# Output row in four column tiles, dense features by DMA into free rows of z, ids laid out by partition

**Trace summary.** The page is one execution under the profiler, slowest core; times in us unless marked ns, Lnnn a source line. Parts: engine busy times, 40 slices in busy tenths (PEclk is TensorE's granted clock), DMA queues, the critical chain, the costliest instruction groups (busy, mean ns, idle before and its releaser), DMA issues.

```text
span 666.2 us, 13967 instructions
## 1 busy us (share of the span) xinstructions
PE 645.2 (97%) x6232; PEld 186.4 (28%) x6232; DVE 525.5 (79%) x500; ACT 113.5 (17%) x129; POOL 437.3 (66%) x456
## 2 busy tenths in 40 slices
PE   4897999999999999999999999999999999999998
PEld 1333333333222222222222222222222222222243
DVE  6996899999889888787878787878887878788600
ACT  3203554535010011001101011011010110110101
POOL 5777777777777777777777777777777777600000
PEclk9899999999999999999999999999999999999999
DMA  8952120111041111111011101011110111000000
GB/s 230 305 122 54 45 45 13 14 14 15 14 155 15 15 14 15 15 14 15 14 14 15 15 14 15 14 15 15 14 15 15 15 15 14 13 1 1 2 1 0
DMA packets 23909, 22.73 MB, mean 34 GB/s; under 512 B 8165, under 2 KB 22213, under 8 KB 23689
## 3 DMA queue, kind: packets, MB, share of 16 engines
q0 software_dynamic: 14528, 7.70, 8.4%
q1 hardware_dynamic: 9032, 13.60, 7.1%
q10 hardware_dynamic: 288, 0.54, 0.3%
HBM read 21.79 MB, written 0.01 MB: 33 GB/s over the span
## 4 chain that ended last, share of the span: by engine, by line
PE 56%; POOL 27%; issue 10%; DVE 5%; DMA 1%; ACT 1%; DVEq 0%; POOLq 0%; ACTq 0%
POOL rows L446 27%; PE z_ps L665 16%; PE t_ps L638 15%; PE aux_ps L615 9%; PE aux_ps L686 5%; PE t_ps L643 4%; PE t_ps L698 4%; DVE prod L573 2%; DVE onehot L559 2%; PE aux_ps L678 1%; PE aux_ps L693 1%; PE t_ps L702 1%; DMA ids<-in_hot_ids 1%; DVE piece L548 1%; PE z_ps L660 1%
## 5 line engine op out<-in xcount | busy, mean ns | idle before, releaser
L446 POOL DMA_INDIRECT rows<-in_tbl,ids_all x448 | 433.9, 969 | 141.7 <-issue 135.9
L573 DVE TENSOR_TENSOR prod<-t_ps,et_odd 128x1024 f32<-128x1024 f32 x180 | 208.8, 1202 | 51.4 <-PE t_ps L638 43.0
L573 DVE TENSOR_TENSOR prod<-t_ps,et_even 128x1024 f32<-128x1024 f32 x180 | 208.1, 1201 | 31.1 <-PE t_ps L638 26.2
L665 PE MATMUL z_ps<-prod,pick_sb 128*32 128x512 f32 x1560 | 213.8, 606 | 1.7 <-DVE prod L573 1.1
L638 PE MATMUL t_ps<-et_hot,w 32*128 32x512 f32 x704 | 102.6, 640 | 0.0
L615 PE MATMUL aux_ps<-onehot,piece 128*32 128x512 bf16 x1176 | 84.1, 394 | 13.8 <-DVE piece L548 12.4
L665 PEld LDWEIGHTS z_ps<-prod,pick_sb 128*32 128x32 f32 x1560 | 31.7, 108 | 159.3 <-DVE prod L573 140.3
L559 DVE TENSOR_SCALAR onehot<-ids,numbers_raw 128x2048 bf16<-128x2048 int16 (+1 forms) x92 | 62.9, 728 | 1.6 <-DMA ids<-in_hot_ids 1.6
L573 DVE TENSOR_TENSOR prod<-t_ps,et_hot 128x1024 f32<-128x1024 f32 (+1 forms) x40 | 42.7, 1112 | 15.6 <-PE t_ps L643 9.6
L686 PE MATMUL aux_ps<-z_even,w 128*32 128x512 f32 x384 | 55.0, 592 | 0.0
L615 PEld LDWEIGHTS aux_ps<-onehot,piece 128*32 128x32 bf16 x1176 | 35.9, 100 | 67.2 <-issue 29.7
(11 more groups left out here) (43 smaller groups left out, 250.9 us busy)
## 6 DMA issues: line engine op xcount, KB each, us to landing
rows<-in_tbl,ids_all POOLq DMA_INDIRECT x448
ids<-in_hot_ids SPq DMA_DIRECT2D x12, 512.0 KB, 8.7
w<-in_w SPq DMA_DIRECT2D x1, 1792.0 KB
w<-in_pairs SPq DMA_DIRECT2D x2, 576.0 KB, 13.4
w<-in_pairs SPq DMA_DIRECT2D x2, 448.0 KB, 12.1
numbers_raw<-in_hot SPq DMA_DIRECT2D x1, 640.0 KB, 13.9
w<-in_pairs SPq DMA_DIRECT2D x2, 320.0 KB, 11.5
numbers_raw<-in_hot SPq DMA_DIRECT2D x1, 512.0 KB, 8.1
```

The source lines that it names most:

```text
L446: nc.gpsimd.indirect_dma_start(rows[:, q % ROW_SLOTS, b, s * DIM:(s + 1) * DIM], None, x[f"tbl_{field}"], bass.IndirectOffsetOnAxis(ap=ids ...
L573: nc.vector.tensor_tensor(prod[:, g % PROD_SLOTS, 2 * half:2 * half + size, :], ps[:, 0:size, :], et(n, right).unsqueeze(1).to_broadcast([ ...
L665: last = nc.tensor.matmul(z_ps[col * DIM:(col + 1) * DIM, :], pick[:, slot, :], prod[:, g % PROD_SLOTS, u, :], start=(block_ > 0 and g == ...
```

**Timings so far.**

| | before |
|---|---|
| median of 3 runs | 669.33 us (668.78 to 670.96) |
| the profiled execution | 668.04 us, its span 666.2 us |
| TensorE busy | 645.2 us (97%) |
| VectorE busy | 525.5 us (79%) |
| GpSimd busy | 437.3 us (66%), 433.9 us of it in 448 gathers of 969 ns |
| GpSimd idle before gathers | 141.7 us, 135.9 us of it with nothing to wait for |
| chain that ended last | TensorE 56%, GpSimd 27%, issue 10%, VectorE 5% |
| granted TensorE clock | 0.995 of full |

**Reference program.**

```python
e = jnp.stack([tbl_f[ids[:, f]] for f in range(40)], axis=1)     # 2048 x 40 x 32
vi, vj = e[:, I, :], e[:, J, :]                                  # all pairs i < j
z = jnp.einsum('bke,kef,bkf->bk', vi, W, vj)                     # 2048 x 780
h = jnp.concatenate([z, dense_ctx], axis=1)                      # 2048 x 796
h = jnp.maximum(h @ W_top1 + b_top1, 0.0)                        # 512
h = jnp.maximum(h @ W_top2 + b_top2, 0.0)                        # 256
y = h @ W_top3                                                   # 1
```

**Change tried.** Three things change. The output row is computed as four column tiles of 128 samples, landing on partitions 0, 32, 64 and 96, instead of one row of 512. The dense features no longer pass through a matmul: they are loaded by four DMAs, issued by ScalarE after its copy of block 0, straight into 16 rows of z that hold no pair, and hid1 waits for all four. The ids of the gathered fields are stored in memory by partition, and are loaded by ScalarE's queue (tile 0) and SyncE's (tiles 1 to 3) instead of GpSimd's.

```diff
-DENSE_SLOT = Z_SLOTS - 1
+DENSE_AT = DIM // 2
...
-    for d in range(DENSE):
-        w1[d // PER * DIM + PER * DENSE_SLOT + d % PER, 0] = top1[PAIRS + d]
-    dense = np.zeros((DIM, BATCH), np.float32)
-    dense[:DENSE] = np.asarray(inputs["dense_ctx"]).T
+    w1[DENSE_AT:DENSE_AT + DENSE, 0] = top1[PAIRS:]
+    dense = np.ascontiguousarray(np.asarray(inputs["dense_ctx"]).T)
...
-    out = {"ids": ids, ...
+    out = {"ids": np.ascontiguousarray(ids.reshape(TILES * BT, P, FIELDS).transpose(1, 0, 2)), ...
...
-    ids_v = x["ids"].rearrange("(t p) f -> p t f", p=P)
-    out_v = out.rearrange("(t b) o -> t o b", b=TB)
+    out_v = out.rearrange("(t q b) o -> t q (b o)", q=PER, b=P)
...
-        y = sb("y", [1, TB])
+        y = sb("y", [P, TB // PER])
...
+        def load_ids(engine, n):
+            engine.dma_start(ids_all[:, n * BT:(n + 1) * BT, :], x["ids"][:, n * BT:(n + 1) * BT, :],
+                             ).then_inc(ids_loaded[n], 16)
...
-            sp.dma_start(pick_dense[:, :, :], x["pick_dense"]).then_inc(pick_loaded, 16)
-            sp.dma_start(dense[:, :], x["dense"]).then_inc(dense_loaded, 16)
+            for n in range(1, TILES):
+                load_ids(sp, n)
...
-                sp.dma_start(out_v[n], y[:, :]).then_inc(y_stored, 16)
+                sp.dma_start(out_v[n], y[0:P:DIM, :]).then_inc(y_stored, 16)
...
-            for n in range(TILES):
-                pool.dma_start(ids_all[:, n * BT:(n + 1) * BT, :], ids_v[:, n * BT:(n + 1) * BT, :],
-                               ).then_inc(ids_loaded[n], 16)
...
             act.dma_start(numbers_raw[:, 0:middle], x["hot"][:, 0:middle]).then_inc(first_loaded[0], 16)
+            load_ids(act, 0)
             act.dma_start(numbers_raw[:, middle:last], x["hot"][:, middle:last]).then_inc(first_loaded[1], 16)
...
                 nc.scalar.activation(z_place(n, b), z_ps[:, :], ACT.Copy).then_inc(z_taken, 1)
+                if b == 0:
+                    act.wait_ge(z_taken, Z_ORDER[n, b] + 1)
+                    act.dma_start(z_hot[DENSE_AT:DENSE_AT + DENSE, n, :], x["dense"][:, n * TB:(n + 1) * TB],
+                                  ).then_inc(dense_loaded, 16)
...
-                    nc.scalar.activation(y[:, :], aux_ps[0:1, :], ACT.Copy).then_inc(aux_taken, 1)
+                    nc.scalar.activation(y[:, :], aux_ps[:, 0:TB // PER], ACT.Copy).then_inc(aux_taken, 1)
...
-                        pe.wait_ge(pick_loaded, 32)
-                        pe.wait_ge(dense_loaded, 16)
-                    if block_ == 0:
-                        for a in range(PER):
-                            nc.tensor.matmul(z_ps[a * DIM:(a + 1) * DIM, :], pick_dense[:, a, :],
-                                             dense[:, n * TB:(n + 1) * TB], start=True, stop=False,
-                                             tile_position=(0, a * DIM))
+                        pe.wait_ge(pick_loaded, 16)
...
-                        start=(block_ > 0 and g == column[0]), stop=(g == column[-1]),
+                        start=(g == column[0]), stop=(g == column[-1]),
...
             def out_row(t):
-                return nc.tensor.matmul(aux_ps[0:1, :], w3[:, t:t + 1], h2[:, t, :],
-                                        start=(t == 0), stop=(t == HID2 // P - 1))
+                for q in range(PER):
+                    last = nc.tensor.matmul(aux_ps[q * DIM:q * DIM + 1, 0:P], w3[:, t:t + 1],
+                                            h2[:, t, q * P:(q + 1) * P], start=(t == 0), stop=(t == HID2 // P - 1),
+                                            tile_position=(0, q * DIM))
+                return last
...
                             pe.wait_ge(z_taken, Z_ORDER[n, Z_BLOCKS - 1] + 1)
+                            pe.wait_ge(dense_loaded, 16 * TILES)
```

More of the change, by code:

```diff
@@ L225, in constants @@
             pick[p, r, PER * r + p // DIM] = 1.0
-    pick_dense = np.zeros((DIM, PER, P // PER), np.float32)
-    for d in range(DENSE):
-        pick_dense[d, d // PER, PER * DENSE_SLOT + d % PER] = 1.0
-    return {"ident": np.eye(P, dtype=np.float32), "pick": pick, "pick_dense": pick_dense}
+    return {"ident": np.eye(P, dtype=np.float32), "pick": pick}
 def lay_out(inputs):
@@ L254, in lay_out @@
                 w1[col * DIM + PER * slot + s, block] = top1[pair(min(i, j), max(i, j))]
-    for d in range(DENSE):
-        w1[d // PER * DIM + PER * DENSE_SLOT + d % PER, 0] = top1[PAIRS + d]
-    dense = np.zeros((DIM, BATCH), np.float32)
-    dense[:DENSE] = np.asarray(inputs["dense_ctx"]).T
+    w1[DENSE_AT:DENSE_AT + DENSE, 0] = top1[PAIRS:]
+    dense = np.ascontiguousarray(np.asarray(inputs["dense_ctx"]).T)
     numbers = np.arange(P)[:, None] + P * np.arange(ROW_NUMBERS // 2)[None, :]
     numbers = np.concatenate([numbers, -numbers], axis=1).astype(np.float32)
-    out = {"ids": ids, "hot_ids": np.ascontiguousarray(ids[:, list(HOT_FIELDS)].T.astype(np.int16)),
+    out = {"ids": np.ascontiguousarray(ids.reshape(TILES * BT, P, FIELDS).transpose(1, 0, 2)), "hot_ids": np.ascontiguousarray(ids[:, list(HOT_FIELDS)].T.astype(np.int16)),
            "hot": np.concatenate([numbers, hot.reshape(P, -1)], axis=1), "pairs": w, "dense": dense, "w1": w1,
@@ L290, in dlrm_tower_kernel @@
         pick = sb("pick_sb", [P, Z_SLOTS, P // PER])
-        pick_dense = sb("pick_dense_sb", [DIM, PER, P // PER])
         ident = sb("ident_sb", [P, P])
@@ L294, in dlrm_tower_kernel @@
         rows = sb("rows", [P, ROW_SLOTS, BT, P])
-        dense = sb("dense", [DIM, BATCH])
         ids_all = sb("ids_all", [P, TILES * BT, FIELDS], INT32)
```

**Outcome.** Faster: a run takes 0.68% less time than it did.

The changed kernel takes 663.67 us (663.17 to 666.39, 6 runs) against 669.07 us (667.75 to 670.96, 6 runs) before: the ratio is 0.9932, 95% interval [0.9918, 0.9946], so 4.5 us (3.6 to 5.5) of 669 us. The two medians alone lie further apart (5.4 us): four of the six runs took 663.2 to 663.8 us, two took 665.8 and 666.4 us. The profiled execution took 663.46 us, its span is 661.7 us. The page after: span, busy time by engine, and the chain that ended last by engine and by line.

What follows compares the result with a forecast made beforehand. Bound: GpSimd's gathers and TensorE meeting near 501 us, then a TensorE chain. Meeting point 3.8 us sooner, plus 0.4 us for a row and 1.0 us at the end: 5.2 us, 669.3 to 664.1 us; range 660.8 to 667.4 us.

Steps and rivals of the forecast that it cites:

- What comes before 501 us is saved only if both sides move: Where GpSimd's gathers and TensorE meet, shortly before the last batch tile: meeting point moves by about 3.8 us.
- GpSimd's side: Gathers up to 501 us: ids by ScalarE's queue, first gather at about 6 us, 4 us sooner, kept in full.
- TensorE's side: TensorE's work before 501 us: dense matmuls gone 2.8 us, two shorter output rows 0.9 us, sum 3.7 us.
- the way to the other side: Kernel start and ScalarE's evictions: id load delays first look-ups, dense loads hold up evictions; 671.5 us, slower 0.03.
- The dense term: TensorE between 39 and 225 us: dense matmuls go, about 0.85 us per tile, 3.4 us, counted as 2.8 us.
- Behind the meeting: TensorE chain after 501 us: one more output row 0.4 us, and the end about 1.0 us.
- the third row: The one output row after 501 us, in four column tiles: 0.4 us saved.
- the end: Last pair of output matmuls and the 0.59 us copy from one partition: shrink together by about 1.0 us.

**Why the prediction was right, and which terms were off.**

The prediction counted 3.8 us up to the point near 500 us where TensorE meets GpSimd's gathers, and 1.4 us behind it, 5.2 us in all; the profiled executions show 2.9 and 1.6, 4.5 us. The main cause of the gain is that both chains that meet there got shorter together: the last gather that TensorE needs starts 2.9 us sooner (496.32 instead of 499.24 us), TensorE arrives 2.5 us sooner, and its wait for rows falls from 0.63 to 0.24 us. TensorE's chain behind that point got shorter by another 1.6 us. With the id loads alone put back to GpSimd, TensorE waited 6.36 us for gathered rows at that point and the kernel took 0.9976 of the time before instead of 0.9932: the 1.6 us that stayed are about what lies behind the point. With the id loads alone changed in the old kernel it got 0.16% slower. Neither half alone brings the gain. That the total came out so near is in part luck: one term of the sum was missing, others were too small, and the gathers ran faster in this execution than in others.

- "What comes before 501 us is saved only if both sides move": right. The turn that waited for rows moved from 502.40 to 499.51 us, 2.9 us, predicted 3.8. (By the prediction's own terms it is 4.0 us: TensorE, which was 0.6 us early before and comes 3.7 us sooner, would still have waited for rows that come 4.0 us sooner.)
- GpSimd's side, predicted 4 us sooner by an id load that would land near 6 us: mis-sized. The load was issued at 1.20 us but the first gather came at 8.03 us, 1.94 us sooner. In this execution the stream gained another 1 us on its way (its last gather started 2.9 us sooner), all of it in its first 64 gathers: 84.8 us to the 65th instead of 85.9, and 483.4 against 483.3 us from there to the last. Three other kernels whose gathers started at 8.1 us started their last at 576.4, 577.3 and 577.6 us, so about 1 us of pace differs between executions. The one at 576.4 us had its look-ups late, as here, and the other two had not; whether the one brings the other wasn't tested. With a pace as in those two, an estimate from their starts, 1.1 to 1.3 us less of the 2.9 would be left.
- TensorE's side, predicted -3.7 us: the terms for the work were low (dense 3.2 us where 2.8 was counted, two output rows 0.92 us each where 0.9 was counted for both, on the ground that VectorE sets the step), but the step that failed is that the late start was left out of the sum and kept only as the way to the other side. The id load, put ahead of the second half of the first hot table on ScalarE's queue, let ScalarE take that half up at 10.08 instead of 7.92 us. The first product with the weights started at 35.73 instead of 33.16 us, which took 2.57 us back. With the id loads back on GpSimd the half was taken up at 8.09 us; with them alone changed in the old kernel, at 10.13 us: the changed id loads are shown to be the cause of that delay. That it is their place on the queue is likely, as the id loads were in flight in those microseconds before, too; no run moved the place alone.
- Of the 2.57 us, the id load accounts for 0.9 us (the third look-up's matmuls start at 27.46 instead of 26.57 us). The other 1.7 us is the clock: the same 102 matmuls took 8.35 us instead of 6.66. TensorE's rows in the kernel before, then after (timeline), and the clock after (windows):

```profile
18.25 7.05 PE L615 MATMUL aux_ps<-onehot,piece 128*32 128x512 bf16 x96 [2.58 <-DVE piece L548]
26.57 6.66 PE L615 MATMUL aux_ps<-onehot,piece 128*32 128x512 bf16 x102 [1.27 <-DVE piece L548]
```

```profile
19.13 5.36 PE L615 MATMUL aux_ps<-onehot,piece 128*32 128x512 bf16 x96 [2.48 <-DVE piece L548]
27.46 8.35 PE L615 MATMUL aux_ps<-onehot,piece 128*32 128x512 bf16 x102 [2.96 <-DVE piece L548]
```

```profile
27.00:28.00 1.00, 0.54 (x8) 0.77 1.07 317
28.00:29.00 1.00, 1.00 (x16) 0.50 1.09 345
29.00:30.00 1.00, 1.00 (x16) 0.50 1.15 203
30.00:31.00 1.00, 1.00 (x16) 0.53 0.86 116
31.00:32.00 1.00, 1.00 (x28) 1.00 0.49 136
```

  Both executions have one such stretch at half the clock (1.2 GHz) here. Before, it fell into the second look-up (granted 0.63 from 18 to 22 us; 7.05 us for its 96 matmuls, 5.36 after), behind which TensorE waited 1.27 us for the next table anyway; after, it fell into the third, behind which TensorE goes on without a wait, so all of it delays the first product. Where it falls is not settled by the change: of three other kernels with the early id load, two had their third look-up only 1.0 us late, and one 2.7 us.
- The dense term was read from a row of four matmul records in 0.83 us. That row ends where the window ended, at 40 us; each tile has eight such records, in 1.06 us at the last tile (line below). What leaves the schedule is 0.84 to 0.93 us for each tile: at the first, from the start of the products to that of the sums, it was 1.89 us and is 1.05. So the 0.85 us for each was nearly right by luck, and the discount from 3.4 to 2.8 us too large: 3.2 us of it showed.

```profile
225.03 1.06 PE L660 MATMUL z_ps<-dense,pick_dense_sb 32*32 32x512 f32 x8
```

- Behind the meeting, predicted 1.4 us (0.4 for the third row, 1.0 for the end): measured 1.6 us, near it by luck, as its terms were off both ways. The third row gave 1.22 us (the difference of the copies on either side went from -2.89 to -4.11 us), the end 0.6 us by its matmuls and 0.3 us by the copy (0.28 instead of 0.59 us), and the store from four partitions, which the prediction left out, took 0.5 us back: 0.4 us for the end, not 1.0.
- The way to the other side, dense loads issued by ScalarE that hold up its evictions: their cost is small. ScalarE's next instruction behind such a load starts 0.4 to 0.5 us after the copy of z, and TensorE's gain over that stretch is still 3.23 us.

The Trainium skill, TensorEngine Tiling (Array Packing), Key Properties, says that different tiles of the array can load weights and multiply in parallel. The trace agrees: eight matmuls of 128 columns in four column tiles span 0.40 us, two of 512 columns in one tile 1.02 us.

The Trainium skill, DMA: Bandwidth & Descriptors, "Two DMAs through the same engine are not ordered", says that within one queue of one DMA engine descriptors start in order. The trace agrees as far as it goes: with 80 KB put ahead of it on its queue, the second half-table was issued 0.5 us later and took 8.4 us from issue to landing, 6.7 before.

**What to carry to other kernels.**

When a wait of half a microsecond joins two long chains, price both of them up to that point: the smaller of the two savings is what counts, and parts that look worthless or even harmful alone can be what lets the others through. A load that helps one chain start must be placed on a queue with an eye on what now stands behind it. When such parts are tested one at a time, their losses don't add up to the gain of the whole.

**What the runs showed of the hardware.**

A long wait cost TensorE more than the wait. With the id loads put back it stood without work for 6.36 us; its granted clock was 0.50 (1.2 of 2.4 GHz) when the wait ended at 501.11 us and up to 504 us, and full again from 505 us. Of the 3.7 us by which that kernel was behind the changed one at the next copy of z (522.83 against 519.14 us), 2.3 us stood at the rows (501.11 against 498.85 us); the other 1.4 us came with the lower clock. Two of that kernel's ten runs had a mean clock as high as the changed kernel's (0.995; the others 0.990 to 0.992) and took 665.1 us instead of 666.7 to 668.9; whether the low stretch was missing there, no trace shows. The Trainium skill, TensorE: Matmul & The Clock Gate, "HAM oscillation — how this bites in real kernels", tells of waits for data after which TensorE starts at the lower clock; the rows agree.

A store of 2 KB from four partitions took 0.4 to 0.5 us longer from its issue to the end of the span than the same 2 KB from one: 1.9 to 2.0 us in three kernels, 1.5 us in the three that store from one. The issue alone is 0.50 us instead of 0.23. Why isn't shown.
